# Product-key routing: normalised tiles on ScalarE, scores signalled in halves, 22 idle products in place of 32

**Profile.** The page is one execution under the profiler, slowest core; times in us unless marked ns, Lnnn a source line. Parts: engine busy times, 40 slices in busy tenths (PEclk is TensorE's granted clock), DMA queues, the critical chain, the costliest instruction groups (busy, mean ns, idle before and its releaser), DMA issues. The chain is left out here.

```text
span 1718.5 us, 34477 instructions
## 1 busy us (share of the span) xinstructions
PE 1443.5 (84%) x11608; PEld 978.2 (57%) x11608; DVE 1302.9 (76%) x2924; ACT 872.4 (51%) x1414; POOL 421.2 (25%) x666
## 2 busy tenths in 40 slices
PE   4478988999877888888878888888989999999990
PEld 2233457777664455555545555555755678888870
DVE  7879869777868999999989999999782134444446
ACT  5401311111117899989888989899321133333330
POOL 0046013232314311111111111111017624444440
PEclk9689999999998899999999999999999999999995
DMA  4140199000025999999999999999233356577867
GB/s 122 49 147 1 42 297 133 19 13 20 13 64 135 163 184 176 183 188 178 185 160 188 167 197 172 186 164 161 82 108 125 114 186 192 155 260 233 268 219 251
DMA packets 546911, 253.53 MB, mean 148 GB/s; under 512 B 466225, under 2 KB 529842, under 8 KB 545362
## 3 DMA queue, kind: packets, MB, share of 16 engines
q1 hardware_dynamic: 518850, 220.75, 61.8%
q0 software_dynamic: 8976, 24.65, 3.8%
q10 hardware_dynamic: 18944, 6.29, 1.7%
HBM read 131.47 MB, written 59.10 MB: 111 GB/s over the span
## 5 line engine op out<-in xcount | busy, mean ns | idle before, releaser
L1272 DVE TENSOR_SCALAR_CACHE_REDUCE c_scores<-c_psS,c_sq 128x1024 f32<-128x1024 f32 x256 | 313.7, 1280 | 17.6 <-PE c_psS L1078 17.2
L1272 DVE TENSOR_SCALAR_CACHE_REDUCE ctxT<-c_psS,c_sq 128x1024 f32<-128x1024 f32 x256 | 313.4, 1278 | 3.2 <-PE c_psS L1078 1.5
L1078 PE MATMUL c_psS<-c_kh,c_qh 48*128 48x512 bf16 x1024 | 202.4, 397 | 107.2 <-DVE c_scores L1272 55.8
L1240 ACT ACTIVATE c_counts<-c_scores,c_row 128x2048 int16<-128x2048 f32 x128 | 255.4, 1996 | 17.1 <-DMA c_countsD<-c_counts 14.1
L1240 ACT ACTIVATE c_counts<-ctxT,c_row 128x2048 int16<-128x2048 f32 x128 | 255.4, 1995 | 16.4 <-DMA c_countsD<-c_counts 12.7
L1105 PE MATMUL c_psO<-c_countsD,c_vh 128*32 128x128 f16 x3072 | 215.9, 221 | 0.0
L1171 POOL TENSOR_SCALAR c_row<-c_row 128x1 f32<-128x1 f32 x256 | 73.4, 287 | 552.8 <-DVE c_scores L1272 287.2
L1786 PE MATMUL d_psH<-d_colsT,d_wide 128*128 128x128 f32 x1476 | 185.7, 276 | 0.1
L1105 PEld LDWEIGHTS c_psO<-c_countsD,c_vh 128*32 128x32 f16 x3072 | 184.9, 98 | 0.0
L1786 PEld LDWEIGHTS d_psH<-d_colsT,d_wide 128*128 128x128 f32 x1476 | 173.9, 189 | 0.6 <-issue 0.5
L1078 PEld LDWEIGHTS c_psS<-c_kh,c_qh 48*128 48x128 bf16 x1024 | 48.3, 93 | 209.4 <-DVE c_scores L1272 97.1
(11 more groups left out here) (263 smaller groups left out, 2269.3 us busy)
## 6 DMA issues: line engine op xcount, KB each, us to landing
d_wide<-in_wide_d SPq DMA_DIRECT2D x123, 624.0 KB
d_xn_all<-sorted_x SPq DMA_DIRECT2D x123, 130.0 KB, 3.6
sorted_x<-zeros SPq DMA_DIRECT2D x1, 15744.0 KB, 59.7
ctxT<-sorted_y SPq DMA_DIRECT2D x16, 512.0 KB
c_qh<-c_qT SPq DMA_DIRECT2D x14, 384.0 KB, 5.4
keys<-pk_packed ACTq DMA_DIRECT2D x16, 256.0 KB, 3.0
c_qT<-c_staged SPq DMA_DIRECT2D x16, 256.0 KB, 2.9
c_countsD<-c_counts SPq DMA_TRANSPOSE x256, 4.1
```

The source lines that it names most:

```text
L1078: nc.tensor.matmul(psS[:, half, r * BLK:(r + 1) * BLK], qh[rows, q, u, i * P:(i + 1) * P], kh[rows, q, u, half * BLK:(half + 1) * BLK], st ...
L1240: nc.scalar.activation(counts[:, j % RING, :], score_row(j), ACT.Exp, bias=row[:, j % RING, 2:3], scale=-1.0, accum_out=sums[:, q, place:p ...
L1272: nc.vector.tensor_scalar(score_row(j)[:, half * HALFW:(half + 1) * HALFW], psS[:, half, :], sq[:, q, i, u:u + 1], None, ALU.mult, ALU.min ...
```

**Timings so far.**

- time, median of 3 runs: 1716.48 us (1715.3 to 1717.85)
- the profiled execution, own time: 1720.3 us
- its span in the profile: 1718.5 us
- mean granted TensorE clock: 0.957
- busy share of the span: TensorE, VectorE, ScalarE, GpSimd: 84%, 76%, 51%, 25%
- product-key stage, first block: 88.4 to 208.9 us of the span

**Computes.**

```python
def _layernorm(x, axis=-1, eps=1e-05):
    m = jnp.mean(x, axis=axis, keepdims=True)
    v = jnp.var(x, axis=axis, keepdims=True)
    return (x - m) / jnp.sqrt(v + eps)

def _L0_ffn_ref(x, Wq, keys, e_down, e_up):      # H, K, DK, NK = 4, 8, 64, 128
    q = (x @ Wq).reshape(b, t, H, 2, DK)
    q1, q2 = (q[..., 0, :], q[..., 1, :])
    sim1 = jnp.einsum('bthd,hkd->bthk', q1, keys[:, :, 0, :])
    sim2 = jnp.einsum('bthd,hkd->bthk', q2, keys[:, :, 1, :])
    s1, i1 = jax.lax.top_k(sim1, K)
    s2, i2 = jax.lax.top_k(sim2, K)
    all_scores = (s1[..., :, None] + s2[..., None, :]).reshape(b, t, H, K * K)
    all_indices = (i1[..., :, None] * NK + i2[..., None, :]).reshape(b, t, H, K * K)
    final_scores, pk_idx = jax.lax.top_k(all_scores, K)
    final_indices = jnp.take_along_axis(all_indices, pk_idx, axis=-1)
    ...

x = x + _L0_xattn_ref(..., _layernorm(x, axis=-1), ctx_2048)
x = x + _L0_ffn_ref(_layernorm(x, axis=-1), ...)
x = x + _L1_xattn_ref(_layernorm(x, axis=-1), ctx_2048, ...)
x = x + _L1_ffn_ref(_layernorm(x, axis=-1), ...)
```

**Change tried.** ScalarE writes the normalised tiles, as x * scale + shift, three ahead of the loop and then one behind each evacuation. The shift (-mean / deviation) is one more small operation on VectorE, whose end is now what the first normalised tile waits for. The semaphore of the scores counts each half of 512 columns, and VectorE waits for a half ahead of its first and its fifth MAX8. The idle products are 22.

```diff
@@ gpsimd
-            def norm(i):
-                if i >= 4:
-                    pool.wait_ge(s["transposed"], tiles_done + i - 3)
-                nc.gpsimd.tensor_scalar(xn[:, i % 4, :], resid[:, i, :], mv[:, i, 0:1], work[:, 2, i:i + 1],
-                                        ALU.subtract, ALU.mult).then_inc(s["normed"], 1)
...
-            pool.wait_ge(g["rstd_ready"], 1)
-            for i in range(NORMED_AHEAD):
-                norm(i)
             for i in range(TILES):
-                if i + NORMED_AHEAD < TILES:
-                    norm(i + NORMED_AHEAD)
                 if V_SCALED_AT <= i < V_SCALED_AT + CH * BLKS:
                     round_values((i - V_SCALED_AT) // CH, (i - V_SCALED_AT) % CH)
                 pair_sums(i)
@@ scalar
+            def norm(i):
+                if i >= 4:
+                    act.wait_ge(s["transposed"], tiles_done + i - 3)
+                norm_tile_scalar(nc, xn[:, i % 4, :], resid, work, i, s["normed"])
+
+            act.wait_ge(g["rstd_ready"], 1)
+            for i in range(NORMED_AHEAD):
+                norm(i)
             for i in range(TILES):
                 act.wait_ge(s["transposed"], tiles_done + i + 1)
                 nc.scalar.activation(xnT[:, :, i * P:(i + 1) * P],
                                      psT[:, i % 2, 0:DIM].rearrange("p (c t) -> p c t", c=CH),
                                      ACT.Copy).then_inc(s["evacuated"], 1)
+                if i + NORMED_AHEAD < TILES:
+                    norm(i + NORMED_AHEAD)
@@ vector
-            norm_statistics(nc, dve, link, stats, mv, work, s["var"], s["std"], layer, g["rstd_ready"])
+            norm_statistics(nc, dve, link, stats, mv, work, s["var"], s["std"], layer)
+            norm_shift(nc, mv, work, g["rstd_ready"])
 
             def largest_keys(i):
-                dve.wait_ge(s["scored"], i + 1)
                 part = psS[:, i % 2, :].rearrange("p (g k) -> p g k", g=G8)
                 tv = top_v[:, i % 2, :, :]
                 for q in range(G8):
+                    if q % (G8 // 2) == 0:
+                        dve.wait_ge(s["scored"], 2 * i + 1 + q // (G8 // 2))
                     last = nc.vector.max(tv[:, q, :], part[:, q, :])
@@ tensor
-            keep_busy(nc, ident, psD[:, 0, :], 32)
+            keep_busy(nc, ident, psD[:, 0, :], 22)
...
                 for n in range(2):
                     for c in range(CH):
                         last = nc.tensor.matmul(psS[:, j % 2, n * BLK:(n + 1) * BLK], xnT[:, c, j * P:(j + 1) * P],
                                                 mix[:, c, n * BLK:(n + 1) * BLK], start=(c == 0), stop=(c == CH - 1))
-                last.then_inc(s["scored"], 1)
+                    last.then_inc(s["scored"], 1)
```

**Forecast.** VectorE was taken to bound the product-key stage after its opening, where TensorE's idle products hold up the scores. 1.4 - 0.2 + 0.8 = 2.0 us, so 1716.5 - 2.0 = 1714.5 us, range 1712.0 to 1717.3 us.

**Outcome.** Change in run time: -0.29%.

| | before | after |
|---|---|---|
| time, median of 11 runs each | 1716.04 us (1710.84 to 1719.18) | 1711.2 us (1709.25 to 1716.41) |
| the profiled execution, own time | 1720.3 us | 1710.11 us |
| its span in the profile | 1718.5 us | 1708.4 us |
| mean granted TensorE clock in it | 0.957 | 0.961 |

The ratio of the times is 0.9971, with a 95% interval of 0.9959 to 0.9984: 5.0 us less, between 2.7 and 7.0 (the medians differ by 4.8 us, the means by 4.1).

A forecast was written before the change was run, and what follows sets the result against it.

The forecast's parts named there:

- The idle products: Opening of the product-key stage: 22 instead of 32 end 1.4 us sooner, less about 0.2 us for transposes at half clock.
- the opening: Start of the product-key stage, up to VectorE's first MAX8 passes: the only place that can pay, 2.0 us in all.
- The scores signalled in halves: First tile of scores: VectorE does four MAX8 before it must wait for the second half, saving about 0.8 us.
- The move to ScalarE: Normalised tiles in the opening: ScalarE takes 0.59 us each, so two are ready when the idle products end; no separate gain.
- off the path: After the opening VectorE sets the pace, so GpSimd's 1.22 us per normalised tile and later score signals cost no time.
- The clock as the other side: Clock stays at 0.50 for one or two score tiles, each 3.7 us longer: 1720 us; slower by over 0.2% had chance 0.06.
- everything behind it moves by as much: Stages after the opening, such as the choice of experts, start sooner by the same 2.0 us.
- The range: Whole kernel: the time was to lie between 1712.0 and 1717.3 us, around the forecast of 1714.5 us.

**Why the prediction was right about the opening and wrong about the time.**

**The measured outcome, and its cause.** The kernel became 5.0 us faster (ratio 0.9971, interval 0.9959 to 0.9984), where 2.0 were forecast. The cause that is shown is the shorter opening of the product-key stage: its first block took 118.4 us in place of 120.5, and with the later stages left out of both kernels the change is worth 2.5 us by the medians (518.82 to 516.34) and 2.1 by the means. The full kernel with 22 idle products and the scores signalled in halves, but its tiles left on GpSimd, has the same ratio, 0.9971, as the whole change. The other 2.5 us, so far as they are more than scatter, arise behind the product keys, in lines that the change does not touch, and what sets them is not settled.

**The idle products: right.** The forecast was that 22 products end 1.4 us sooner than 32, and that the transposes give 0.2 back at the lower clock. They took 4.85 us, against 6.23; with the transposes at half clock the first scores start 5.75 us into the stage in place of 6.92, 1.2 us sooner. With 32 products put back alone and the later stages left out, the block grew by 1.1 us and the time by 1.6.

**The scores signalled in halves: right.** The forecast was 0.8 us, since VectorE can do four of eight MAX8 before it waits for the second half. In the trace it does four, waits 0.82 us, and is through 4.67 us after the first score pass in place of 5.46: 0.8 us sooner. No kernel had this part alone; the number is the trace's.

**The move to ScalarE: no gain that the times show, but not quite off the path.** The forecast gave it no term of its own and used it only for two tiles to be ready when the idle products end, which they were. With the tiles back on GpSimd and the later stages left out, 516.48 us were measured against 516.34. With the move alone in the full kernel the ratio to the kernel before was 0.9992, interval 0.9979 to 1.0004. That GpSimd lies off the path depends on the clock: where it rose early and the 22 idle products took only 4.0 us, TensorE waited 0.77 us for GpSimd's second tile and scores started 5.7 us into the stage, against 5.0 with ScalarE. The Trainium skill, "ScalarE: Activation LUTs", section "What ACT_TABLE_LOAD costs", gives about 280 ns and 0.833 ns an element for an activation with one operand from a pointer, and some 93 ns for a second; for 256 elements that is an estimate of 586 ns. The trace agrees, with 590 ns for a tile.

**The clock as the other side: did not come.** The strongest way to a slower kernel was that with ten products fewer the clock stays low for a tile or two of scores. In the profiled execution it was 0.50 (1.2 GHz) up to 93.0 us, and 1.00 (2.4 GHz) in the stretch from 93.5 us, ahead of the first scores at 93.89. It was close: in the changed kernel with the later stages left out the clock was 0.50 up to 94.5 us and the scores started at 94.56. By the forecast's own terms two tiles of scores at the low clock would have cost 5.4 us (twice 3.7 less 2.0), where it said 5. Where the clock rises moves from one execution to the next: 22 idle products took 4.85 us in three of the profiled executions and 3.97 to 4.06 in three others; 32 took 6.19 to 6.56. The Trainium skill, "TensorE: Matmul & The Clock Gate", Part 1, section "What's actually happening", says that the monitor of the gate runs free of the program, so that one kernel meets the rise at different points in different runs. By that page a term such as the idle products has a spread of its own, and the traces agree with it: in the kernels with 22 products it is 0.9 us.

**The step that failed: "everything behind it moves by as much".** The block ended 2.1 us shorter, as summed. But the later stages were taken to follow rigidly, and they do not. Attention took 723.2 us in the profiled execution of the kernel before and 716.5 in that of the changed one. Between them lie two short stretches, in which TensorE waited 1.14 and 1.85 us for transposed counts from the DMA, the granted clock then fell to its lower level, and VectorE waited for scores: it was busy 8.09 of 10 us in the first, against 10.00 of 10 in the changed kernel at full clock. Not all of the 6.7 us is the change's, as two executions with the attention of the kernel before, one with the experts and one without, differ by 3.3 us there. A kernel that had the whole change, and in addition 32 idle products at the end of the block that made this block 2.2 us longer, took 1721.83 us: 10.6 more than the changed kernel, not 2.2, and 1.0037 of the kernel before (interval 1.0023 to 1.0051), although its second block starts when that kernel's does. This is far outside the scatter, as its fastest run (1720.8 us) is slower than the slowest of the changed kernel (1716.41). So a shift of 2 us and 32 instructions in one stage moved the stages behind it by a further 8 us. Which of the two does it, the shift or the added instructions, was not tried.

**What stays open.** Whether the further 2.5 us are a steady effect of the new timing or instruction stream on attention and the experts, or partly scatter. For a steady effect speak two kernels with the shorter opening, of 11 and 12 runs, both at 0.9971, where 0.9988 to 0.9985 would be the opening alone. By the means they gain 4.1 and 4.5 us, against 2.1 with the later stages left out; each of these gaps, 2.0 and 2.4 us, is about twice its standard error, which is on the edge of scatter. Against any simple form of it speaks the kernel with the delay, which by an effect of the start time alone would have come back to the time before. With only the experts left out the difference was 3.5 us by the medians and 2.4 by the means, in runs that spread over 5 us, which places the rest neither in attention nor behind it. That low clock and longer times go together is shown (the 11 runs of the changed kernel range from 1709.25 us at a mean clock of 0.961 to 1716.41 at 0.955); which one starts the other was not tried. In the two falls of the kernel before the wait for the DMA comes first, but waits as long (1.50 us there, 1.91 in the changed kernel) pass elsewhere with the clock at 1.00.

**The range was too narrow.** Only three runs were known ahead of the forecast, and they spread over 2.6 us. Eleven runs of the kernel before spread over 8.3 us.

**What to carry to other kernels.**

Work out what an opening costs from the one engine that really waits: here the idle products counted, and by the trace the last half of the first scores; the engine that normalised the tiles counted only where the clock rose early. A gain of 2 us found in one stage is not yet 2 us of the whole where later stages hover at the edge of a wait or of a fall of the clock: here it came out as 5, and a delay of 2 as a loss of 10. The range should be made from the scatter of the later stages, not from the sum. To measure a gain of that size, cut the later stages out of both kernels and compare those.

**What the runs showed of the hardware.**

- The granted clock falls in the midst of an attention loop that keeps TensorE busy for some 83% of the time (510.67 of 615 us in the changed kernel), behind waits of only 1 to 2 us, and the stage is some 3 us longer for each such fall (716.5 and 717.8 us with only the common fall, 720.3 with one more, 723.2 with two more). Waits of the same length, up to 1.91 us, also pass without a fall.
- Where the clock rises in the same idle products moves from one execution to the next: 22 of them took from 3.97 to 4.85 us.
- A delay of 2.2 us on TensorE, wholly at full clock, lengthened a kernel of 1711 us by 10.6 us, of which 6.8 us lie in attention by the profiled executions.
- An added wait on a semaphore that has long been reached, ahead of the fifth MAX8 of each tile, costs nothing to be seen: 128 MAX8 are busy 26.7 us with it and without it, and the 5.5 us that VectorE is idle before them with it are all in the first tile (4.68 and 0.82).
